# Relative-position bias of an attention: one matmul per 128 tokens and two strips, in place of per-token and per-distance sums

**Profile.** One profiled execution on the slowest core, in us unless ns is written; L12 is line 12 of the kernel. 1 busy time (PEld: TensorE's weight loads), 2 busy tenths in 40 slices (PEclk: granted clock), 3 DMA queues, 4 the chain that ended last, 5 costly groups with the idle time before them and its releaser, 6 DMA issues. The chain is left out here.

```text
span 500.1 us, 14247 instructions; the slowest of 8 cores (491.0 to 500.1 us)
## 1 busy us (share of the span) xinstructions
PE 405.4 (81%) x6006; PEld 268.0 (54%) x6006; DVE 329.1 (66%) x562; ACT 225.8 (45%) x342; POOL 137.4 (27%) x216
## 2 busy tenths in 40 slices
PE   1997498768999598635899999967599989998964
PEld 1765355333467455423677998844355455554442
DVE  3788873767856779979587332489567868881054
ACT  2697134103553386531122213033267667777922
POOL 2043381000000059310914120005542444344000
PEclk9999599879999899976699999977559989999995
DMA  7600059900300050000043357487530464412001
GB/s 196 227 2 2 0 74 134 131 3 8 81 3 3 1 184 2 0 1 1 7 140 113 89 99 161 108 193 198 153 99 35 134 161 117 124 57 76 3 0 42
DMA packets 50730, 39.51 MB, mean 79 GB/s; under 512 B 29830, under 2 KB 47084, under 8 KB 50604
## 3 DMA queue, kind: packets, MB, share of 16 engines
q1 hardware_dynamic: 49388, 32.33, 29.2%
q0 software_dynamic: 1280, 6.29, 3.3%
HBM read 20.37 MB, written 12.93 MB: 67 GB/s over the span
## 5 line engine op out<-in xcount | busy, mean ns | idle before, releaser
L2403 DVE TENSOR_REDUCE a1c_nm<-a1c_S 128x1 f32<-128x1024 f32 x58 | 68.8, 1218 | 16.1 <-PE a1c_S L2457 16.0
L2330 ACT ACTIVATE a1c_PT<-a1c_ST 128x1024 f32<-128x1024 f32 x51 | 52.2, 1023 | 11.9 <-PE a1c_ST L2457 11.8
L1965 DVE TENSOR_TENSOR a1b_G<-a1b_k,a1b_G 64x512 f32<-64x512 f32 x24 | 16.5, 689 | 32.1 <-PE a1b_k L1974 32.1
L2348 ACT ACTIVATE a1c_Pb<-a1c_S,a1c_nm 128x192 f32<-128x192 f32 (+1 forms) x58 | 24.0, 415 | 28.6 <-DVE a1c_nm L2403 28.6
L2274 POOL DMA_DIRECT2D a_band<-a1c_Pb x16 | 9.1, 566 | 95.6 <-ACT a1c_Pb L2348 95.6
L374 DVE TENSOR_TENSOR f_hlo<-f_h,f_hhi 128x512 f16<-128x512 f32 x32 | 29.8, 936 | 8.2 <-ACT f_hhi L235 7.9
L2283 POOL TENSOR_TENSOR a1c_lt<-a1c_lt 128x256 f32<-128x256 f32 (+5 forms) x56 | 31.7, 566 | 4.4
L2393 DVE COPY a1c_PbT<-a1c_T 96x512 f32<-96x512 f32 x32 | 21.9, 684 | 15.0 <-PE a1c_T L2489 14.8
L1613 POOL TENSOR_SCALAR a1p_edged<-a1p_edged 128x256 f32<-128x256 f32 x1 | 1.0, 1024 | 103.9 <-DMA a1p_blk<-in_blk_dram 103.9
L2457 PE MATMUL a1c_S<-a1c_KR,a1c_Q 54*32 54x512 f16 (+14 forms) x434 | 26.9, 376 | 3.3 <-ACT a1c_Pb L2348 2.3
L229 ACT ACTIVATE f_h<-f_psH,b,a 128x512 f32<-128x512 f32 x32 | 24.7, 773 | 9.7 <-PE f_psH L410 9.6
(11 more groups left out here) (380 smaller groups left out, 1057.2 us busy)
## 6 DMA issues: line engine op xcount, KB each, us to landing
a_band<-a1c_Pb POOLq DMA_DIRECT2D x16, 384.0 KB, 3.4
a_bias<-a1b_G SPq DMA_DIRECT2D x8, 384.0 KB, 5.8
a1c_Dt<-a_band SPq DMA_DIRECT2D x16, 126.0 KB, 2.7
a1c_Q<-a_qk SPq DMA_DIRECT2D x24, 64.0 KB
a1c_KL<-a_qk SPq DMA_DIRECT2D x24, 64.0 KB
a1c_KR<-a_qk SPq DMA_DIRECT2D x24, 64.0 KB
a1c_Gx<-a_bias SPq DMA_DIRECT2D x16, 96.0 KB, 2.5
a1c_Gx<-a_bias SPq DMA_DIRECT2D x16, 80.0 KB, 2.3
```

Of the source, the lines that this page charges most:

```text
L2330: nc.scalar.activation(PT[:, q % 8, :, :], place(q), ACT.Exp).then_inc(s["exp"], 1)
L2348: nc.scalar.activation(Pb[:, band_slot(t), w0:GW], own_scores(t)[:, I * P - 32 + w0:I * P - 32 + GW], ACT.Exp, bias=nm[:, n % 2, col:col + ...
L2403: nc.vector.tensor_reduce(nm[:, n % 2, col:col + 1], own_scores(t), AX.X, ALU.max, negate=True).then_inc(s["max"], 1)
```

**Starting point.**

| stretch of the span, us | PE busy | DVE busy | ACT busy | granted clock | DMA busy share | GB/s |
|---|---|---|---|---|---|---|
| 240 to 250 | 9.23 | 3.88 | 2.37 | 0.73 | 0.03 | 8 |
| 250 to 260 | 10.00 | 8.79 | 2.40 | 1.00 | 0.36 | 122 |
| 260 to 270 | 9.03 | 5.33 | 1.79 | 1.00 | 0.51 | 168 |
| 290 to 310 | 20.00 | 5.48 | 6.45 | 1.00 | 0.67 | 134 |
| 310 to 330 | 15.51 | 9.75 | 1.97 | 0.93 | 0.52 | 128 |
| 330 to 350 | 16.11 | 19.41 | 5.82 | 0.73 | 0.85 | 205 |
| 350 to 370 | 13.17 | 12.31 | 7.93 | 0.53 | 0.55 | 144 |
| 370 to 390 | 19.62 | 14.62 | 12.99 | 0.87 | 0.15 | 56 |
| 390 to 410 | 17.10 | 14.10 | 12.95 | 0.91 | 0.59 | 152 |
| 410 to 430 | 19.27 | 16.50 | 13.93 | 1.00 | 0.46 | 120 |
| 430 to 450 | 18.85 | 16.27 | 15.42 | 1.00 | 0.25 | 78 |

**Reference program.**

```python
def _L1_attn_ref(x, w_qkv, w_proj, b_proj, rpe_q_table, rpe_k_table, rpe_v_table):
    ...
    rel = jnp.arange(N)[None, :] - jnp.arange(N)[:, None]
    rp = clip(rel, -31, 31) + 31
    q, k, v = (qkv[0] * scale, qkv[1], qkv[2])
    attn = jnp.einsum('bhid,bhjd->bhij', q, k)
    qL = jnp.einsum('bhid,hdm->bhim', q, rpe_k_table)
    attn = attn + jnp.take_along_axis(qL, idx, axis=-1)
    kL = jnp.einsum('bhjd,hdm->bhjm', k * scale, rpe_q_table)
    attn = attn + jnp.swapaxes(jnp.take_along_axis(kL, idx, axis=-1), 2, 3)
    attn = jax.nn.softmax(attn, axis=-1)
    out = jnp.einsum('bhij,bhjd->bhid', attn, v)
    S = segment_sum(attn over the buckets of distance)
    out = out + jnp.einsum('inbh,hnd->bhid', S, rpe_v_table)
    return out @ w_proj.T + b_proj
```

**Patch.**

`Bias` is gone. In its place, inside `rel_project`, 18 units of three matmuls (128 or 64 tokens, 8 heads times 64 distances) give each token's product with the table by distance; ScalarE widens each to 128 columns by two copies, and it is stored to DRAM, once by query (`a1_by_query`) and once by key (`a1_by_key`). A load with a skewed address then reads, for each group of heads, strips in which the distance has become a key: `Gx` from the queries' side, in rows of 96 elements, and `Hx` from the keys' side, in rows of 32 elements. Each score tile adds both: `Gx` through the identity as before, and `Hx` as the stationary operand of eight further matmuls of up to 48 columns. Odd heads use the other half of the rows. The first group's queries, keys and strips are loaded within `rel_project`, ahead of the stores of the second half of the heads; queries and keys lie in DRAM so that one transfer fetches 48 rows. The tables have 64 columns in place of 128, and GpSimd makes both sets before `rel_project`. The diff, cut:

```diff
 KQ = 70
 PADW = 32 + S + 32
 VW = HD + 1
...
         CST = nc.dram_tensor("a1_consts", [2, 7, CW], F16, kind="Internal").ap()
+        B = AttendBuffers(nc, ctx, QD, KD_, RQ, RK, END, CST)
         with ExitStack() as parts:
...
+class AttendBuffers:
+    NC_, NQ_, NK_, NG_ = 16 * 8, 16 * 4, 16 * 16, 16 * 16
+    def __init__(self, nc, ctx, QD, KD_, RQ, RK, END, CST):
+        self.QD, self.KD, self.RQ, self.RK, self.END, self.CST = QD, KD_, RQ, RK, END, CST
+        self.Q, self.KLt, self.KRt, self.Gx, self.Hx = [], [], [], [], []
+        self.PT = ctx.enter_context(nc.sbuf_tensor("a1c_PT", [P, 8, 2, CW], F32))
+        self.GxE = ctx.enter_context(nc.sbuf_tensor("a1c_GxE", [P, 2, 2, BW], F32))
+        self.HxE = ctx.enter_context(nc.sbuf_tensor("a1c_HxE", [64 + BW // 2, 2, 2, 32], F32))
+        self.add(nc, ctx)
+        self.s = {n: nc.alloc_semaphore(f"a1b_{n}") for n in ("cst_in0", "cst_in1", "cst_in2", "q_in0", "q_in1", "q_in2",
+                                                              "k_in0", "k_in1", "k_in2", "g_in0", "g_in1", "r_out1", "r_out5")}
...
+            sp.dma_start(self.Q[n][r + 48:r + 50, :, :], bass.AP(CST.tensor, 4 * CW, [[CW, 2], [0, 4], [1, CW]])
+                         ).then_inc(s[f"cst_in{n}"], 16)
+            sp.dma_start(self.Q[n][r + 56:r + 57, :, :], bass.AP(CST.tensor, 4 * CW, [[CW, 1], [0, 4], [1, CW]])
+                         ).then_inc(s[f"cst_in{n}"], 16)
+            for e, K in enumerate((self.KLt, self.KRt)):
+                sp.dma_start(K[n][r + 50:r + 57, :, :], bass.AP(CST.tensor, 7 * e * CW, [[CW, 7], [0, 4], [1, CW]])
+                             ).then_inc(s[f"cst_in{n}"], 16)
+    def load_queries(self, sp, n):
+        rows = 3 * HD
+        for g in range(2):
+            r = 64 * g
+            sp.dma_start(self.Q[n % 3][r:r + rows, :, :],
+                         bass.AP(self.QD.tensor, 4 * n * rows * SQ, [[SQ, rows], [rows * SQ, 4], [1, CW]])
+                         ).then_inc(self.s[f"q_in{n % 3}"], 16)
+            sp.dma_start(self.Q[n % 3][r + 50:r + 54, :, :],
+                         bass.AP(self.END.tensor, 4 * n * S, [[NH * S, 4], [S, 4], [1, CW]])
+                         ).then_inc(self.s[f"q_in{n % 3}"], 16)
+    def load_keys(self, sp, n):
+        rows = 3 * HD
+        for e, K in enumerate((self.KLt, self.KRt)):
+            for g in range(2):
+                for odd in range(2):
+                    r = 64 * (g ^ odd)
+                    sp.dma_start(K[n % 3][r:r + rows, odd:4:2, :],
+                                 bass.AP(self.KD.tensor, (4 * n + odd) * rows * S + CW * g, [[S, rows], [2 * rows * S, 2], [1, CW]])
+                                 ).then_inc(self.s[f"k_in{n % 3}"], 16)
+                    sp.dma_start(K[n % 3][r + 48:r + 50, odd:4:2, :],
+                                 bass.AP(self.END.tensor, 64 * S + (NH * e + 4 * n + odd) * S + CW * g,
+                                         [[32 * S, 2], [2 * S, 2], [1, CW]])).then_inc(self.s[f"k_in{n % 3}"], 16)
...
+    def load_bias(self, sp, n):
+        row, own, half, b = NH * RW, NH * 8 * RW, BW // 2, n % 2
+        done = self.s[f"g_in{b}"]
+        for odd in range(2):
+            here, there = 64 * odd, 64 * (1 - odd)
+            strips = (4 * n + 2 * odd) * 8 * RW + 31
+            for q in range(2):
+                sp.dma_start(self.Gx[b][here + 32 * q:here + 32 * q + 32, :, :, :].rearrange("p c i x -> p (c i) x"),
+                             bass.AP(self.RQ.tensor, 32 * q * own + strips, [[own - 1, 32], [RW, 16], [1, BW]])).then_inc(done, 16)
+            sp.dma_start(self.GxE[there + 32:there + 64, b, :, :],
+                         bass.AP(self.RQ.tensor, 32 * own + strips + 7 * RW, [[own - 1, 32], [8 * RW, 2], [1, BW]])).then_inc(done, 16)
+            for e in range(2):
+                for i in range(2):
+                    sp.dma_start(self.Hx[b][here:here + half, e, i, :, :],
+                                 bass.AP(self.RK.tensor, half * e * (row - 1) + (4 * n + 2 * odd + i) * RW + RW - 33,
+                                         [[row - 1, half], [32 * row, 4 * NQT], [1, 32]])).then_inc(done, 16)
+            sp.dma_start(self.HxE[there:there + half, b, :, :],
+                         bass.AP(self.RK.tensor, 15 * 32 * row + half * (row - 1) + (4 * n + 2 * odd) * RW + RW - 33,
+                                 [[row - 1, half], [RW, 2], [1, 32]])).then_inc(done, 16)
...
@@ -1612,8 +1700,9 @@
         pool.wait_ge(s["rqk_in"], 48)
         do(nc.gpsimd.tensor_scalar(self.edged[:, 1, :, :], self.edged[:, 1, :, :], 0.25, None, ALU.mult))
         do(nc.gpsimd.tensor_scalar(self.BDu[:, 1, :, :, :], self.BDu[:, 1, :, :, :], 0.25, None, ALU.mult))
-        for k in range(KD):
-            self.deviations(pool, 0, k)
+        for n in range(2):
+            for k in range(KD):
...
         do, both = self.tools(pool)
         both(self.BDv[:, :, :], self.BDv[:, :, :], self.vend[:, :, :], ALU.subtract)
         both(self.rvd[:, :, :], self.rvd[:, :, :], self.rv62[:, :, :], ALU.subtract)
-    def gpsimd_last(self, pool):
-        for k in range(KD):
-            self.deviations(pool, 1, k)
     def tools(self, pool):
...
+        def unit(u):
+            m, i = divmod(u, 9)
+            return (1, m, NQT) if i == 8 else (i // 4, m, i % 4)
+        def rows_of(u):
+            return 64 if u % 9 == 8 else P
+        def u_slot(u):
+            return u % 2
+        def e_slot(n):
+            return 1 - n
+        def strip_of(u):
+            m, i = divmod(u, 9)
+            i = 4 if i == 8 else i
+            if m:
+                return B.PT[0:rows_of(u), i, :, :].rearrange("p g (h y) -> p (g h) y", y=RW)
+            return Rt[0:rows_of(u), i, :, :]
         def parts_of(n):
...
+            def write_queries():
+                for slot, part in enumerate((QH, QH, QL)):
+                    for m in range(KD):
+                        sp.dma_start(bass.AP(B.QD.tensor, (8 * m * 3 + slot) * HD * SQ, [[SQ, HD], [3 * HD * SQ, 8], [1, CW]]),
+                                     part[:, m, :]).then_inc(s["q_out"], 16)
+            def write_keys(n):
+                at = CW * n
+                for slot, part in enumerate((KH, KL, KH)):
+                    for m in range(KD):
+                        sp.dma_start(bass.AP(B.KD.tensor, (8 * m * 3 + slot) * HD * S + at, [[S, HD], [3 * HD * S, 8], [1, CW]]),
+                                     part[:, m, 32 + at:32 + at + CW]).then_inc(s["q_out"], 16)
+            def write_unit(u):
+                x, m, j = unit(u)
+                done = s[f"r_out{4 if u == 4 else 5 if u == 13 else m}"]
+                sp.wait_ge(s["Rev"], u + 1)
+                if x:
+                    sp.dma_start(B.RK[P * j:P * j + rows_of(u), 8 * m:8 * m + 8, :], strip_of(u)).then_inc(done, 16)
+                    return
+                for v in range(2):
+                    sp.dma_start(B.RQ[:, 8 * m:8 * m + 8, 2 * j + v, :], strip_of(u)[64 * v:64 * v + 64, :, :]).then_inc(done, 16)
+            def write_values(n):
                 sp.wait_ge(s["Vev"], CT * n + CT)
                 sp.dma_start(VD[32 + CW * n:32 + CW * n + CW, :, :].rearrange("(i p) h d -> p i (h d)", p=P),
                              V[:, n % 2, :, :, :].rearrange("p i h d -> p i (h d)")).then_inc(s["v_out"], 16)
+            def write_ends(n):
                 sp.wait_ge(s["Elo"], n + 1)
                 for m in range(n, 2):
...
-            sp.wait_ge(s["q_out"], 16 * 6)
+            sp.wait_ge(s["Qlo"], parts_done(0, 1))
+            write_queries()
+            sp.wait_ge(s["Qlo"], parts_done(0, 3))
+            write_keys(0)
+            for u in range(8):
+                write_unit(u)
+            sp.wait_ge(s["Qlo"], parts_done(1, 3))
+            write_keys(1)
+            write_unit(8)
+            write_values(0)
+            write_ends(0)
+            write_ends(1)
+            sp.wait_ge(s["q_out"], 16 * 18)
             sp.wait_ge(s["e_out"], 16 * 6)
+            B.load_keys(sp, 0)
+            B.load_queries(sp, 0)
+            sp.wait_ge(s["r_out0"], 16 * 12)
+            sp.wait_ge(s["r_out4"], 16)
+            sp.wait_ge(s["gxe"], 1)
+            B.load_bias(sp, 0)
+            write_values(1)
+            for u in range(9, NRU):
+                write_unit(u)
             sp.wait_ge(s["v_out"], 16 * NC)
             sp.wait_ge(s["pad_out"], 16 * 2)
...
             pool.wait_ge(s["strip"], 2)
             nc.gpsimd.memset(strip[:, 1, :, 0:32], MASKED).then_inc(s["pads"], 1)
-            L.gpsimd_last(pool)
+            nc.gpsimd.memset(B.GxE[:, :, :, :], 0.0).then_inc(s["gxe"], 1)
+            late = B.PT[:, :, :, :].rearrange("p i g (h y) -> p i (g h) y", y=RW)
+            for strips in (Rt[:, :, :, :], late):
+                nc.gpsimd.memset(strips[:, 0:4, :, 0:32], 0.0).then_inc(s["zeros"], 1)
+                nc.gpsimd.memset(strips[:, 4:8, :, RW - 33:RW], 0.0).then_inc(s["zeros"], 1)
...
+                if u % 9 == 8:
```

(176 more changed lines are left out.)

219 lines of the change are left out of this document (47 added, 172 removed).

**Outcome.** The edit cost 6.5% of the run time.

The changed kernel took 537.58 us (median of 4 runs, 535.21 to 540.05) against 505.57 us for the kernel before (4 runs, 503.47 to 514.84): a ratio of 1.0648, 95% interval 1.0571 to 1.0726. The profiled execution took 535.21 us, with a span of 533.4 us on its slowest core. It is 531.7 us for the changed kernel; for the kernel before it is 498.4 us in the profiled execution, 497.5 us beside the first four experiments and 499.2 us beside the last two. The changed kernel was not measured again beside the experiments, so a difference of about 1 us between core spans says nothing.

What follows compares the result with a forecast made beforehand. TensorE was taken to set the pace first, with DMA taking back the gain: 11 us for the second group's late start plus 12 for matmuls, less 10 for clock, gave 504 + 13 = 517; predicted 516 us, range 484 to 545.

Steps and rivals of the forecast that it cites:

- The stage taken away and the units put in: Before the attention: 54 us of TensorE bias stage go, 18 units of 1.0 us come, 18 us in all.
- The start of the attention: End of the projections: some 55 us of queued transfers from about 257 us let the attention begin near 314, not 290.
- The second group: Second group of heads: stores, features and strips take some 45 us, so it begins near 359 against 348, 11 us later.
- the step that failed: Attention after the second group's start: the sum held no further transfer delay beyond those 11 us.
- four times: Strip loads in the attention: 20 to 24 us of all DMA engines for each group, four times.
- The matmuls by key: Score tiles: up to eight more small matmuls each, 22 us in all, partly hidden behind VectorE; 12 us stay.
- A better clock: TensorE: being less dense, it gets a better clock, which gives back 10 us.
- 11 for the strips: Second group's start: 11 us later than before, waiting for stores, features and strips.

Runs made afterwards that it cites:

- the first four experiments: Changed kernel with longer strip runs, diagonals first, second half's stores after the stage, or those stores left out: core spans 519.5, 520.3, 535.8, 518.1 us.
- the last two: Changed kernel without the matmuls by key: 533.08 us, ratio 1.060; and with longer runs, diagonals first, half the strip stores left out together: 505.71 us, ratio 1.004.

**Why the forecast had the direction right and the size wrong.**

The main cause of the outcome: the change moved work from TensorE to the one in-order queue that issues nearly all transfers, and to the DMA engines behind it, and that path of the transfers was then the bottleneck from the end of the projections to the fourth group of heads. With the strips by key read in longer runs, half the strip stores left out and the diagonals fetched ahead of the strips, and with all arithmetic kept, the kernel took 505.71 us, a ratio of 1.004 to the kernel before; the changed kernel has 1.065. No run separates the issuing queue from the 16 DMA engines, which were busy 93.8% of the time while a group's strips were issued.

- **The stage taken away and the units put in.** The forecast took out 54 us of TensorE and put in 18 us of units. Right: TensorE was through with the projections at 290.3 us, where it had been at 270.0 before it began the bias stage, so 20 us. A unit's two copies took 0.38 and 0.60 us.

- **The start of the attention, forecast at 314 us, measured at 325.7.** The forecast priced the transfers ahead of the start at 55 us, and those of the second group at 45. A group's strips held the queue 13.2 us, not 20 to 24: within 13 us the 7,821 packets took 93.8% of 16 engines, 25 ns each, where the forecast had 40 to 47. The two views of the transfers, of the strips and of the second half's stores (queue, kind: packets, MB, share of 16 engines):

```profile
q1 hardware_dynamic: 7821, 1.81, 93.8%
```

```profile
q1 hardware_dynamic: 5493, 4.12, 106.6%
```

  In the second stretch, of 15 us, a packet took 47 ns at 750 bytes; the first moves 230 bytes in 25 ns. Per byte the short packets, which are loads, cost 1.7 times as much as the longer ones, which are stores. The second stretch moved 275 GB/s, where the forecast had 300. The Trainium skill, page "DMA: Bandwidth & Descriptors", section "Why small descriptors are slow (HBM only)", gives each packet a fixed overhead; the two rows agree in direction. What the forecast left out here is that the stage could not end before the second half's stores, 16.3 us of the queue, were issued, since ScalarE's last unit waited for one of them and the queue had to run through. That slip changed nothing in the sum, as an experiment shows: with these stores moved behind the stage's end the first group started at 314.4 us, and the second then waited 26.0 us for its strips in place of 11.3; the median span of a core was 535.8 us against 531.7.

- **The second group, forecast 11 us late, measured 12.0.** The wait was the right one: TensorE waited 11.3 us for the second group's strips. That the size agrees is partly luck. After the first group's strips the forecast had 45 us: 15 for the second half's stores, 20 to 24 for strips, so 6 to 10 for the loads of queries, keys and the like. The queue spent 16.3 us on the stores (307.5 to 323.9), 17.8 on those loads (326.5 to 344.3) and 12.6 on the strips (344.3 to 356.9).

- **After the second group: the step that failed.** The forecast's sum ends with the second group's late start. It priced the strips of groups three and four, "four times", but let only those of group two delay anything. The fetch of the first group's diagonals (the values around the diagonal, read back by distance) stands behind the strips of group three in the same queue. This is the queue of the changed kernel there:

```profile
371.46 2.43 SPq L2220 DMA_DIRECT2D a1c_Q<-a1c_mhl  x4
374.02 1.01 SPq L1638 DMA_DIRECT2D a1c_Gx<-a_by_query  x2
375.07 0.48 SPq L1640 DMA_DIRECT2D a1c_GxE<-a_by_query  x1
375.60 3.10 SPq L1644 DMA_DIRECT2D a1c_Hx<-a_by_key  x4
378.74 0.71 SPq L1647 DMA_DIRECT2D a1c_HxE<-a_by_key  x1
379.49 0.96 SPq L1638 DMA_DIRECT2D a1c_Gx<-a_by_query  x2
380.49 0.49 SPq L1640 DMA_DIRECT2D a1c_GxE<-a_by_query  x1
381.02 5.43 SPq L1644 DMA_DIRECT2D a1c_Hx<-a_by_key  x4
386.50 0.72 SPq L1647 DMA_DIRECT2D a1c_HxE<-a_by_key  x1
387.26 3.15 SPq L2250 DMA_DIRECT2D a1c_Dt<-a_band  x4
```

  The diagonals are issued 13 us after their turn would have come without these strips, and TensorE, at 386.9, stands still for 6.0 us, in the next group for 8.4. The kernel before has the same order, but its strips held the queue 6.0 us there, and its waits for diagonals came to 1.7. With the diagonals put first, and nothing else changed, both waits disappeared and the median span of a core fell from 531.7 to 520.3 us. Behind the shift rows (the row maxima, put into the query buffer), which are issued after the loads of the third group's keys and queries, TensorE waited 8.1 us, where it had waited 4.5; no run took that wait away. From the 17th to the 43rd of the 64 score tiles the lateness grew from 12.0 to 31.4 us: some 19 us for which the sum had no term. The waits named are 16.3 us longer than before; what the other 3 are stays open. The Trainium skill, page "DMA: Bandwidth & Descriptors", section "Anatomy of one DMA — SWDGE (gpsimd) path", says that a wait on a semaphore is made by the issuing sequencer before it hands a transfer on. The trace agrees for SyncE's queue: before the shift rows it waited three times for VectorE's maxima, 51.9 us in all, and issued nothing meanwhile. Between 371 and 390 us it had no such wait; there the issuing of the strips, 13.2 us, held up what stood behind them.

- **The matmuls by key, forecast at 12 us.** Over-sized. Without them the ratio to the kernel before was 1.060 in place of 1.065 (their intervals overlap), and the median span of a core 5.0 us less: 2 to 5 us. The 928 records of them in the page's line were busy 25.1 us, near the 22 that the forecast started from, but by luck: it counted eight a tile at 48 ns, and the profile has about 16 records a tile, two for each of the eight, at 27 ns. Most of that ran beside other matmuls: the last 16 tiles took 29.9 us with them and 27.8 without. Transfers hardly held these tiles up (0.5 us and none); at 2.1 us for 16 tiles, a kernel in which no tile waited for transfers would pay about 8 us for all 64 (an estimate from these two times).

- **A better clock, forecast to give back 10 us.** It gave nothing, and no run shows such a gain from a less dense TensorE. The granted clock was lower than before, 0.838 on average against 0.892, and it fell where TensorE stood still:

```profile
294.20:307.50 13.30, 0.00 (x0) 0.00 (x0) 0.00 (x0) 0.00 (x0) 0.00 (x0) 0.54 0.93 141
307.50:324.00 16.50, 0.00 (x0) 0.00 (x0) 0.00 (x0) 1.33 (x3) 0.00 (x0) 0.50 1.10 264
```

  These are the stretch, its length, the busy time of PE, PEld, DVE, ACT and POOL, the granted clock, the DMA share and GB/s. With no matmul in 30 us the clock went to its lower level, 1.2 GHz, and it was still there when the attention started (0.50 from 324 to 326). What the lower clock itself cost, no run separates from the waits that brought it.

So the sum was 11 for the strips, 12 for matmuls, less 10 for the clock; the traces have 12, about 2, none, and 19 that were missing. The over-sized matmuls and the clock that gave nothing cancel each other, which is luck; the missing 19 us are most of the difference between 516 and 537.6.

**What to carry to other kernels.**

When a change takes work off a compute engine by letting transfers do it, price the queue that issues them like an engine: list its transfers in order from the last point where it was idle, with each one's time, and see which small, urgent one comes to stand behind a large one. A late start that is mended ahead of a saturated queue only becomes a later wait. Putting an urgent transfer of 0.5 MB ahead of a bulk load was worth 11 us here, nearly as much as leaving out half of the strips' stores (14).

**What was not expected of the hardware.**

Issuing seems to have a price of its own: the 20 loads of the first group's keys and queries took 7.9 us to issue (286.3 to 294.2), 0.4 us each, while the 16 DMA engines were busy 48% of the time. It also grows with the packets: four strip loads of 96 KB took 3.10 to 5.43 us to issue in the queue shown above, in 768 runs each, and 1.81 us, 0.45 each, once each had 48 runs of 2 KB. And a stretch in which most packets were of 128 and 384 bytes took 25 ns for each, about half of the 47 ns that the kernel before averages at 655 bytes, so a price per packet taken from longer ones overrates them.
